# The last head's softmax sums: inverted by VectorE straight from PSUM, in place of a round trip through memory

## What was changed

VectorE multiplies head 10's half of tile 5 as soon as its inverse is there. The tile 5 work of head 11 stands ahead of the rests of t = 3: in two halves, a reciprocal of 64x512 from the 64 PSUM rows of sums into `x1`, and a product with the 64 rows of values from PSUM. ScalarE no longer copies the last head's sums out, and SyncE has no round trip. SyncE loads the last tile of `x1` after those products. TensorE waits for the `wl` pieces (t, 1) one by one.

```diff
 @block.sync
-    g = HEADS - 1
-    sp.wait_ge(att.sums_out, 2 * g + 2 + 2 * HB)
-    sp.dma_start(den_scr[g:g + 1, :], att.den[g % 2]).then_inc(att.den_stored[g % 2], 16)
-    sp.wait_ge(att.den_stored[g % 2], 16 * (g // 2 + 1))
-    sp.dma_start(den_t[:, g % 2, :], den_scr[g].rearrange("(p c) -> p c", p=P)).then_inc(den_loaded, 16)
-    sp.wait_ge(rec_done, HEADS)
-    sp.dma_start(rec_scr[g].rearrange("(p c) -> p c", p=P), rec_t[:, g % 2, :]).then_inc(rec_stored, 16)
-    sp.wait_ge(rec_stored, 16 * HEADS)
-    spread_inverse(sp, rec_scr, rb, rb_loaded, g)
     sp.wait_ge(att.lo_done, after(TURNS, ST, -1))
     sp.wait_ge(att.fl_done, 5 * NBLK)
-    for t in range(CT):
+    for t in range(CT - 1):
         sp.dma_start(x1[:, t, :], x[t * P:(t + 1) * P, :]).then_inc(x_loaded[t], 16)
+    sp.wait_ge(on_done, CT + 1)
+    sp.dma_start(x1[:, CT - 1, :], x[(CT - 1) * P:, :]).then_inc(x_loaded[CT - 1], 16)
 @block.scalar
-    take_sums(act, att, HEADS - 1)
+    act.wait_ge(att.pv_done, after(TURNS, 2 * ST, -1))
 @block.vector
+    last, rec = CT - 1, x1[0:D, CT - 1, :]
+    dve.wait_ge(rb_loaded[last], 16)
+    dve.tensor_tensor(o_raw[0:D, last, :], o_raw[0:D, last, :], f(rb[0:D, last, :]), ALU.mult)
     dve.wait_ge(att.pv_done, after(TURNS, 2 * ST, -1))
-    t = CT - 1
-    dve.tensor_copy(o_raw[D:P, t, :], att.ps_o[0:D, :]).then_inc(taken, 1)
+    dve.wait_ge(att.fl_done, 5 * NBLK)
     for t in range(1, CT):
-        if t == 3:
-            dve.wait_ge(den_loaded, 16 * HEADS)
-            dve.reciprocal(rec_t[:, (HEADS - 1) % 2, :], den_t[:, (HEADS - 1) % 2, :]).then_inc(rec_done, 1)
-        for h in range(2 if t == CT - 1 else 0):
-            dve.wait_ge(rb_loaded[t], 32)
-            dve.wait_ge(taken, 1)
-            dve.tensor_tensor(o_raw[:, t, half(h)], o_raw[:, t, half(h)], f(rb[:, t, half(h)]), ALU.mult).then_inc(on_done, 1)
+        for h in range(2 if t == 3 else 0):
+            dve.reciprocal(rec[:, half(h)], att.ps_o[D:P, half(h)]).then_inc(taken, 1)
+            dve.wait_ge(taken, h + 1)
+            dve.tensor_tensor(o_raw[D:P, last, half(h)], att.ps_o[0:D, half(h)], rec[:, half(h)], ALU.mult).then_inc(on_done, 1)
 @block.tensor
     pe.sem_inc(flt.t_mm, NT)
-    pe.wait_ge(wl_done, EARLY + len(PIECES))
     for s in range(FIRST, ITEMS):
         ...
         for t in range(CT):
+            if s == FIRST:
+                pe.wait_ge(wl_done, EARLY + PIECES.index((t, 1)) + 1)
```

## The computation

```python
t = x.reshape(B, C, N).transpose(0, 2, 1)          # x = group norm of the input
qkv = t @ w_qkv + b_qkv
...
attn = jax.nn.softmax(jnp.einsum('bhnd,bhmd->bhnm', q, k) * SCALE, axis=-1)
o = jnp.einsum('bhnm,bhmd->bhnd', attn, v)
o = o.transpose(0, 2, 1, 3).reshape(B, N, C)
o = o @ w_proj + b_proj                            # then x + o
```

## The kernel as it stood

| | us |
|---|---|
| Time before, median of 3 (lowest, highest) | 644.71 (641.71, 645.08) |
| The profiled execution's own time | 642.91 |
| Its span on the slowest core (2) | 641.1 |
| Spans of cores 0 to 7 | 634.3, 630.0, 641.1, 631.8, 640.3, 638.4, 633.5, 641.0 |
| TensorE busy on core 2 | 605.2 (94%) |
| VectorE, ScalarE, GpSimd busy on core 2 | 443.4, 377.3, 145.2 |

### Profiler output for the unedited kernel

The page is one execution under the profiler, slowest core; times in us unless marked ns, Lnnn a source line. Parts: engine busy times, 40 slices in busy tenths (PEclk is TensorE's granted clock), DMA queues, the critical chain, the costliest instruction groups (busy, mean ns, idle before and its releaser), DMA issues.

```text
span 641.1 us, 8728 instructions; the slowest of 8 cores (630.0 to 641.1 us)
## 1 busy us (share of the span) xinstructions
PE 605.2 (94%) x3167; PEld 511.7 (80%) x3167; DVE 443.4 (69%) x613; ACT 377.3 (59%) x598; POOL 145.2 (23%) x151
## 2 busy tenths in 40 slices
PE   2899999999999999999999999999999888899996
PEld 1688999888887787778778777877778687799985
DVE  2873323453457888888888888975766879786775
ACT  2343222222168898998889898898720245854761
POOL 4410000000030033033213201020644049324015
PEclk9889999999999999999999999999979898889999
DMA  8426999443357764684487368000340071032002
GB/s 217 133 82 206 271 278 278 150 164 116 132 145 190 160 161 84 138 191 125 74 183 170 67 138 181 18 18 18 105 180 0 1 199 34 15 103 86 2 1 98
DMA packets 74145, 78.73 MB, mean 123 GB/s; under 512 B 34644, under 2 KB 57044, under 8 KB 73976
## 3 DMA queue, kind: packets, MB, share of 16 engines
q1 hardware_dynamic: 72232, 72.76, 42.8%
q0 software_dynamic: 1872, 5.43, 2.8%
HBM read 51.83 MB, written 26.29 MB: 122 GB/s over the span
## 4 chain that ended last, share of the span: by engine, by line
PE 78%; DVE 9%; ACT 4%; DMA 4%; issue 3%; POOL 1%; POOLq 0%; SPq 0%; ACTq 0%; DVEq 0%
PE a_ps L551 15%; PE a_ps L554 8%; PE a_ps_m L190 7%; PE a_ps L674 6%; PE a_ps L235 6%; PE a_ps L675 6%; PE a_ps L676 6%; PE a_ps L236 6%; PE f_ps_b L1213 4%; PE f_ps_i L1232 4%; PE p_ps L1012 3%; PE f_ps_f L1177 3%; PE f_ps_a L1195 3%; DMA o_raw<-in_x 2%; ACT x L246 1%
## 5 line engine op out<-in xcount | busy, mean ns | idle before, releaser
L224 DVE TENSOR_REDUCE a_mx<-a_ps_m 128x1 fp32r<-128x1024 f32 x96 | 117.1, 1220 | 32.4 <-PE a_ps_m L190 32.2
L263 DVE TENSOR_TENSOR a_pl<-x,xt 128x1024 fp32r<-128x1024 f32 x96 | 117.6, 1225 | 14.6 <-ACT xt L254 14.4
L246 ACT ACTIVATE x<-a_ps 128x1024 f32<-128x1024 f32 x96 | 97.9, 1020 | 25.4 <-PE a_ps L236 22.8
L254 ACT ACTIVATE xt<-x 128x1024 fp32r<-128x1024 f32 x96 | 101.7, 1060 | 2.8
L551 PE MATMUL a_ps<-vd,xt 128*128 128x512 f32 x288 | 90.7, 397 | 1.3 <-POOL rb L356 1.3
L674 PE MATMUL a_ps<-xt,vd 128*128 128x512 f32 x192 | 75.7, 394 | 0.5 <-ACT x L282 0.5
L235 PE MATMUL a_ps<-a_q,a_k 128*128 128x512 f32 x192 | 76.0, 396 | 0.0
L675 PE MATMUL a_ps<-a_pl,vd 128*128 128x512 f32 x192 | 75.5, 393 | 0.0
L236 PE MATMUL a_ps<-a_q,a_k 128*128 128x512 f32 x192 | 75.5, 393 | 0.0
L676 PE MATMUL a_ps<-xt,vd 128*128 128x512 f32 x192 | 75.4, 392 | 0.0
L551 PEld LDWEIGHTS a_ps<-vd,xt 128*128 128x128 f32 x288 | 54.8, 191 | 13.1 <-POOL rb L356 1.3
(11 more groups left out here) (171 smaller groups left out, 1073.5 us busy)
## 6 DMA issues: line engine op xcount, KB each, us to landing
qk_scr<-x SPq DMA_DIRECT2D x24, 512.0 KB, 3.0
a_q<-qk_scr SPq DMA_DIRECT2D x36, 256.0 KB, 6.8
a_k<-qk_scr SPq DMA_DIRECT2D x36, 256.0 KB, 7.2
wp<-in_L_conv_w_qkv SPq DMA_DIRECT2D x9, 768.0 KB, 8.5
v_scr<-x SPq DMA_DIRECT2D x24, 256.0 KB, 5.3
vd<-v_scr SPq DMA_DIRECT2D x12, 512.0 KB, 9.2
w_scr<-xt POOLq DMA_DIRECT2D x8, 509.2 KB, 7.2
o_raw<-in_x SPq DMA_DIRECT2D x6, 512.0 KB, 11.6
```

The source lines that it names most:

```text
L224: dve.reduce_max(att.mx[:, r, c:c + 1], att.ps_m[:, :], axis=AX.X).then_inc(att.max_read, 1)
L246: act.activation(att.prob[:, s % RP, :], att.ps_s[:, s % RS, :], ACT.Exp, scale=1 / math.sqrt(D)).then_inc(att.exp_done, 1)
L254: act.activation(att.ph[:, s % RP, :], att.prob[:, s % RP, :], ACT.Copy).then_inc(att.hi_done, 1)
L263: dve.tensor_tensor(att.pl[:, w, :], att.prob[:, w, :], f(att.ph[:, w, :]), ALU.subtract).then_inc(att.lo_done, 1)
```

## Expected

TensorE was taken as the bound where the change acts; 5.8 us removed against 3.6 + 2.8 = 6.4 us added made it 0.6 us slower. Forecast 645.0 us, range 639.0 to 648.8.

## Measured

The kernel needs nearly the same time, 0.47% more.

| | before | after |
|---|---|---|
| Median of 19 runs each, us | 644.71 | 647.14 |
| Ratio to before, 95% interval | | 1.0047 [1.0029, 1.0066] |
| Span of the slowest core in the profile, us | 641.1 | 646.7 |
| Mean over 8 cores: start of the projection | 448.1 | 448.3 |
| Mean over 8 cores: length of the projection | 61.5 | 65.3 |

The account below looks back on a forecast made before the run.

Parts of the forecast that it names:

- The memory round trip and its pause go away.: After the matmuls of t = 4: TensorE's 3.02 us wait for the rests of tile 5 is taken away.
- It could give back 3.0 + 2.8 = 5.8 us.: Behind t = 4: 3.0 us of TensorE's wait plus 2.8 us lost to the 0.50 clock could be regained.
- Each reciprocal takes 2.9 us.: VectorE, ahead of the rests of t = 3: 0.17 + 509 x 0.0054 = 2.9 us per half, 5.8 us both.
- TensorE stands still for 3.6 us in front of t = 3.: First rest of t = 3 ready at 461.3, wanted by TensorE at 457.74, so a new wait of 3.6 us.
- The clock falls behind the new pause as before.: Behind the new pause at t = 3: the granted clock drops as before, costing 2.8 us.
- The pause and its clock cost 6.4 us.: At t = 3: 3.6 us of standing still plus 2.8 us of clock, 6.4 us added.
- The separate waits for weights are worth nothing.: TensorE's single waits for the weights: worth nothing, since the last pieces are long done.
- the sum of +0.6 us: Whole kernel: 5.8 us removed, 6.4 us added, so 0.6 us slower, one pause exchanged for an earlier one.
- The rival cause: Experiments' theory on VectorE's rests: with copies TensorE still waits 2 us or more at t = 3 to 5; no chance given.

Follow-up runs that it names:

- the six kernels: Before (1), changed (1.0047), and four variants: both reciprocals copied 0.9949, first copied 1.0004, reciprocals behind t = 4 1.0003, before with weights awaited by tile 0.9994.

## Afterwards

### Why the prediction was right in direction, and where its sum missed

The main cause of the outcome: on VectorE a reciprocal of 64x512 takes 3.36 us, and two of them stand ahead of work that TensorE needs next. TensorE's wait in the first 23 us of the projection rose from 2.0 us in the mean of the cores to 4.9. With both reciprocals replaced by copies of 0.69 us, which leaves the inversion out, and nothing else changed, it was 0.7, and the kernel took 0.9949 of the time before instead of 1.0047. The reciprocals thus cost some 6.3 us (0.98% of 644.71, give or take 2), and the rest of the change gives back 3.3 us: net 3.0 us slower. The mean length of the projection says the same, 59.0 us with copies, 61.5 before, 65.3 changed.

- *The memory round trip and its pause go away.* Right. VectorE's wait of 3.39 us for the inverse is in no row of the changed kernel. *It could give back 3.0 + 2.8 = 5.8 us.* This step failed: with the copies the kernel gained 3.3 us. That kernel still waits 0.7 us; at 1.5 us of projection for each us of waiting, which the six kernels show from first to last, the gain without any pause would be some 4.3 us (an estimate). The 5.8 was read from core 2, one of the two worst. In the same profile TensorE waited 3.0 us on cores 2 and 7, but 1.2 to 2.5 us on the other six, and of those only core 4 had a granted clock under 1.00 in its first 23 us. Which cores are the worst changes from one execution to the next, so a slowest core can't be priced by what that one core lost.
- *Each reciprocal takes 2.9 us.* Measured 3.36 us, 16% more. The two tiny ones, 197 ns for 8 elements and 170 ns for 3, gave a slope of 5.4 ns; from 8 to 512 elements it is (3360 - 197) / 504 = 6.3 ns. That a long one is slow was right; no run has one over 128 rows, so that 64 rows save nothing is not shown. This step put two reciprocals at 5.8 us, and they took 6.7.
- *TensorE stands still for 3.6 us in front of t = 3.* This step failed too: it stood still for 4.9 us on every core. The reciprocals account for 0.9 of the 1.3 us; from the last product to TensorE's start took 1.2 us (a first rest of 1.07 us beside GpSimd, and the start behind it) where 0.7 was put, another 0.5; the two products, 1.4 us instead of 1.6, gave 0.2 back, and the start was 0.1 later.
- *The clock falls behind the new pause as before.* Right on core 2: 0.50 for 5.7 us. And it is now so on all eight cores (means of 0.85 to 0.93 over the first 23 us), where before only three had lost clock there.
- *The pause and its clock cost 6.4 us.* No run measures this alone. The reciprocals in place of copies cost some 6.3 us for 4.2 us more of waiting; at 1.5 for each us the whole 4.9 us come to 7.3 us (an estimate), so this term was too small, for the pause was.
- *The separate waits for weights are worth nothing.* Right for the time: 0.9994 [0.9965, 1.0023] alone. On one early core, whose TensorE had waited 1.3 us for the last weights, the projection was 1.5 us shorter without that wait (one execution of each).

So the sum of +0.6 us came out at +3.0 us by two terms, the pause too short and the gain too large. Core 2 shows the first by itself. It had the same clock in both kernels (0.85 over the first 23 us), waited 4.9 us instead of 3.0, and its projection grew from 64.2 to 66.0 us: +1.8, where the sum with 4.9 in place of 3.6 gives +1.9. The rest is the other cores: most had lost less than core 2 before and lose about the same now, so the mean projection grew by 3.8 us. The forecast of 645.0 us lies 0.3 above before, where the sum gives 645.3, and the chances for over half a per cent faster and slower, 0.25 and 0.27, leaned to neither side: that the direction came out right says little.

The rival cause, that VectorE is late because its rests collide with GpSimd and the loads of `x`, is partly true and did not decide. Ahead of the reciprocals four rests take 2.74 us, 0.69 each; the six after them take 8.71 us, 1.45 each, beside GpSimd's weight pieces. With copies in place of the reciprocals the six are as slow, 8.76 us, and TensorE waits 0.7 us. The slow rests come from GpSimd and not from the loads: one rest beside the loads alone took 0.75 us, one beside GpSimd alone 1.91 us. The load of the last tile of `x`, which now waits for the products, did not hold TensorE up: behind its first 23 us of the projection TensorE waited 2.6 us in the changed kernel and 3.0 us before, in the mean of the cores.

### What to carry to other kernels

Price an operation on rows as long as those it will run on: a reciprocal of 8 elements looks like any small instruction, one of 512 takes five times a multiplication. Spreading 1024 sums over 128 partitions (8 elements for each, 0.2 us) through memory is slow in latency, but nearly free for the engine. The direct way had the last tile ready 12.0 us after the projection's start, where it was 15.0 on the same core, and held up everything queued behind it on VectorE for 8.2 us. Judge a pause by how many cores have it and not by the slowest core of one execution: here the average core lost 4.1 us and the slowest 3.0. Count what the clock takes behind it: here 1.5 us of the stage for each us of waiting, the us itself included.

### What the runs showed of the hardware

**Beside GpSimd, VectorE operations with an operand in PSUM kept their pace, and those with two in SBUF did not.** In the changed kernel the product at 459.26 (values in PSUM, inverse in SBUF) took 0.68 us in the middle of GpSimd's row of pieces (458.26 to 467.98), and both reciprocals took 3.36 us on every core. The copies from PSUM took 0.69 us each, with GpSimd busy for four fifths of the first and one fifth of the second. The rests, which read two SBUF tiles, went from 0.69 us to 1.45 us in the mean. The Trainium skill, "SBUF — State Buffer", section "Who interferes with whom", says that a VectorE instruction with two SBUF inputs contends with a GpSimd instruction that reads SBUF, and that one with at most one SBUF input, outside the 2-port modes, does not. The trace agrees with both halves: 1.45 us for the one and 0.68 us for the other.

The loads of `x` are not the cause. Two windows of core 2, after, first with the loads and without GpSimd, then the reverse (busy us of TensorE, its weight loads, VectorE, ScalarE and GpSimd with counts; then granted clock, DMA share, GB/s):
```profile
453.10:455.10 2.00, 2.00 (x11) 1.63 (x10) 2.00 (x4) 2.00 (x5) 0.00 (x0) 1.00 0.97 346
469.20:471.00 1.80, 1.80 (x6) 1.33 (x5) 1.80 (x2) 0.51 (x1) 1.80 (x2) 0.50 0.00 0
```
In the first, with the DMA engines 97% busy, each of the four rests took 0.75 us (2.74 us for all, as they overlap a little). In the second, with no DMA at all, one rest took 1.91 us (469.11 to 471.02). Not each rest beside GpSimd was slow: the one that started at 455.09, just before GpSimd's piece at 455.19, took 0.75 us.

**The same waits did not always cost clock.** In the kernel before, cores 4 and 5 both waited 2.5 us in two pieces, the longest 1.8 us. The same window of both, core 4 first and then core 5:
```profile
466.37:472.00 5.63, 4.97 (x15) 3.91 (x15) 5.49 (x9) 0.00 (x0) 1.83 (x2) 0.70 0.93 352
...
466.37:472.00 5.63, 5.63 (x26) 4.65 (x25) 4.55 (x8) 1.32 (x2) 1.77 (x3) 1.00 0.29 88
```
Core 4 got 15 matmuls done in it and core 5 got 26 (core 4 began the projection 1.6 us later, so part of its pause lies inside the window; its granted clock of 0.70 does not come from that). Near the end of the projection it was the other way round. There every core of both kernels waits 2.3 us for another operation of VectorE; behind that wait core 5's clock fell and core 4's did not. The wait of core 5 and the window behind it:
```profile
PE p_ps_t L842 <- DVE xt L853: 2.3, 1, 2.3
503.90:507.40 3.50, 3.50 (x14) 2.72 (x12) 2.11 (x4) 0.98 (x2) 0.00 (x0) 0.51 0.02 5
```
So both cores lost about as much clock, and the projection took 62.5 us on core 4 and 61.6 us on core 5. Behind that late wait the clock fell on three cores of the kernel before, on five with the two copies, and on all eight of the changed kernel; what decides it is not shown. A clearer pair is in the kernel that differs from before in the waits for weights alone: four of its cores waited 1.8 + 0.7 us at the same place; core 2 kept 1.00 through the whole projection (60.7 us), and cores 1, 5 and 7 fell to 0.50 behind the wait (61.8, 61.7 and 64.0 us). In the changed kernel, with 4.9 us, no core kept its clock.
